# Thirteen operations change places in the VectorE, ScalarE and GpSimd streams of a gated delta-rule layer

### Which function is being tuned?

```python
def step(St, inp):                      # one token, per head: St is 128 x 128
    qt, kt, vt, gt, bt = inp
    St = St * jnp.exp(gt)[..., None]
    err = jnp.einsum('bhk,bhkv->bhv', kt, St)
    St = St + bt[..., None, None] * kt[..., None] * (vt - err)[..., None, :]
    ot = jnp.einsum('bhk,bhkv->bhv', qt, St)
    return (St, ot)
...
h = _rmsnorm(x, norm1_w)
q = _short_conv(h @ wq, conv_q).reshape(bsz, seq, H, HD)      # 4 taps, then silu; k and v alike
...
g = (h @ f_a @ f_b).reshape(bsz, seq, H, HD) + dt_bias.reshape(H, HD)
g = -jnp.exp(A_log)[:, None] * jax.nn.softplus(g)
beta = jax.nn.sigmoid(h @ b_w)
o = _kda(q, k, v, g, beta)              # l2 norms of q and k, then the scan of step
gate = (h @ g_a @ g_b).reshape(bsz, seq, H, HD)
og = o * jax.nn.sigmoid(gate)
og = og * jax.lax.rsqrt(jnp.mean(og * og, axis=-1, keepdims=True) + EPS)
x = x + (og * onorm_w).reshape(bsz, seq, P) @ wo
h2 = _rmsnorm(x, norm2_w)
return x + jax.nn.silu(h2 @ w1) * (h2 @ w3) @ w2
...
x = _layernorm(x + attention(x))
x = _layernorm(x + ternary_ffn(x))
```

### Which lines change?

Only the order of calls in the slots of three engines differs. On VectorE the additions and softplus parts of the ahead slots and the operations of the levels change places with each other; `residual` now stands ahead of `one_minus_p(2)`, `level_kq(2)` ahead of `turn_x(1)`, `level_kq(4)` ahead of `copy_low(4)`, `level_kq(6)` behind `copy_low(0)` and `scaled_v` ahead of `level_kq(0)`. On ScalarE `copy_xt(5)` and the second `decay_ln` come earlier. On GpSimd `zero_x`, `first_q` and `key_norms` come earlier and `first_x` later. No instruction is added, removed or resized, and TensorE's stream is the same.

```diff
--- before.py
+++ after.py
@@ -946,10 +946,10 @@
                     decay_exp(a)
                 if back:
                     copy_x(b)
+                    copy_xt(5, b)
                 if ahead:
                     decay_exp(a + 1)
                 if back:
-                    copy_xt(5, b)
                     minus_last_p(b)
                 if ahead:
                     decay_exp(a + 2)
@@ -959,10 +959,12 @@
                     square_z(o)
                 if back:
                     copy_xt(6, b)
+                if ahead:
+                    decay_ln(a // GROUP, 1)
+                if back:
                     copy_k(b)
                     copy_u0(b)
                 if ahead:
-                    decay_ln(a // GROUP, 1)
                     decays(a)
                 if back:
                     copy_state(b)
@@ -1213,11 +1215,11 @@
                 a = (t // GROUP + 1) * GROUP
                 if back:
                     one_minus_p(3, b)
+                    level_kq(4, b)
                 if last:
                     y_add(l, 1)
                 if back:
                     copy_low(4, b)
-                    level_kq(4, b)
                     turn_x(3, b)
                 if outp:
                     gated_output(o)
@@ -1238,45 +1240,47 @@
                     taps(2, f)
                 if ahead:
                     decay_x(a)
-                if back:
-                    level_kq(6, b)
                 if middle:
                     copy_low(0, m)
+                if back:
+                    level_kq(6, b)
                 if ahead:
                     decay_x(a + 1)
                     decay_x(a + 2)
                 if middle:
+                    scaled_v(m)
+                if ahead:
+                    decay_exp1(a // GROUP, 0)
+                if middle:
                     level_kq(0, m)
                 if ahead:
                     decay_x(a + 3)
-                    decay_exp1(a // GROUP, 0)
                 if middle:
-                    scaled_v(m)
                     first_level(m)
                 if ahead:
                     decay_exp1(a // GROUP, 1)
                 if middle:
                     copy_low(1, m)
-                    level_kq(1, m)
                 if ahead:
                     decay_soft(a // GROUP, 0)
+                if middle:
+                    level_kq(1, m)
                 if outp:
                     output_squares(o)
                 if middle:
                     one_minus_p(1, m)
+                    copy_low(2, m)
                 if ahead:
                     decay_soft(a // GROUP, 1)
                 if middle:
-                    copy_low(2, m)
+                    level_kq(2, m)
                     turn_x(1, m)
-                    level_kq(2, m)
                 if outp:
                     y_add(o, 0)
+                if back:
+                    residual(b)
                 if middle:
                     one_minus_p(2, m)
-                if back:
-                    residual(b)
-                if middle:
                     level_kq(3, m)
                     copy_low(3, m)
                     turn_x(2, m)
@@ -1395,20 +1399,20 @@
                 b, o, l = t - 1, t - 2, t - 3
                 if outp:
                     level(2, o)
+                    zero_x(o)
                     level(3, o)
                     level(4, o)
-                    zero_x(o)
                 if back:
                     first_k(b)
+                    first_q(b)
                 if outp:
                     level(5, o)
                 if back:
-                    first_q(b)
-                    first_x(b)
+                    key_norms(b)
                 if outp:
                     level(6, o)
                 if back:
-                    key_norms(b)
+                    first_x(b)
                     level(0, b)
                     level(1, b)
                 if last:
```

### Where does the old version spend its time?

One profiled execution on the slowest core, in us unless ns is written; L12 is line 12 of the kernel. 1 busy time (PEld: TensorE's weight loads), 2 busy tenths in 40 slices (PEclk: granted clock), 3 DMA queues, 4 the chain that ended last, 5 costly groups with the idle time before them and its releaser, 6 DMA issues. The chain is left out here.

```text
span 571.8 us, 26949 instructions; the slowest of 8 cores (563.1 to 571.8 us)
## 1 busy us (share of the span) xinstructions
PE 504.3 (88%) x11568; PEld 420.3 (74%) x11568; DVE 390.4 (68%) x1026; ACT 288.5 (50%) x703; POOL 232.5 (41%) x320
## 2 busy tenths in 40 slices
PE   6978889979897989898899798999888989998995
PEld 5866767768786877776788576777777767787883
DVE  1866868948787879777788687868686864523344
ACT  3732545846555566754555378645455544441110
POOL 3041554426454552454556235454545455310000
PEclk9876999969999999899999999999899998999998
DMA  6994011120212111211121100112010000000000
GB/s 165 280 293 120 3 32 57 30 69 30 68 32 77 32 58 31 67 32 59 39 76 34 58 6 28 59 31 84 8 63 9 18 24 3 3 1 2 0 1 18
DMA packets 23542, 30.03 MB, mean 53 GB/s; under 512 B 4672, under 2 KB 16000, under 8 KB 23424
## 3 DMA queue, kind: packets, MB, share of 16 engines
q1 hardware_dynamic: 23424, 28.31, 16.5%
HBM read 28.04 MB, written 0.26 MB: 50 GB/s over the span
## 5 line engine op out<-in xcount | busy, mean ns | idle before, releaser
L1351 POOL TENSOR_TENSOR ksuf<-ksuf,totals 128x256 f32<-128x256 f32 x96 | 68.3, 712 | 198.3 <-PE bank L430 198.3
L1065 DVE SCALAR_TENSOR_TENSOR conv<-bank,conv_all,conv 128x253 f32<-128x253 f32 (+2 forms) x288 | 124.7, 474 | 9.9 <-ACT conv L793 2.3
L376 PE MATMUL bank<-hT,w_qkv 128*128 128x256 f32 x384 | 105.1, 420 | 2.3 <-issue 2.3
L1112 DVE TENSOR_TENSOR kq<-kq,totals 128x512 f32<-128x512 f32 x96 | 73.5, 766 | 17.9 <-PE bank L430 17.7
L376 PEld LDWEIGHTS bank<-hT,w_qkv 128*128 128x128 f32 x384 | 75.1, 205 | 11.5
L430 PE MATMUL bank<-kq,ksuf 128*32 128x32 f32 (+2 forms) x2944 | 68.3, 207 | 4.6 <-issue 3.9
L430 PEld LDWEIGHTS bank<-kq,ksuf 128*32 128x32 f32 (+1 forms) x2944 | 52.7, 117 | 25.3 <-issue 21.8
L793 ACT ACTIVATE conv<-bank,conv_all 128x256 f32<-128x256 f32 x96 | 40.1, 471 | 48.7 <-PE bank L376 48.1
L483 PE MATMUL bank<-X_low,IP_low 32*32 32x16 f32 x2048 | 31.5, 181 | 16.3 <-issue 11.0
L838 ACT ACTIVATE X_low<-bank 128x64 f32<-128x64 f32 x64 | 14.3, 224 | 61.8 <-PE bank L483 61.6
L449 PE MATMUL bank<-X_low,low 32*32 32x16 f32 x2048 | 31.2, 182 | 15.9 <-issue 7.3
(11 more groups left out here) (158 smaller groups left out, 1019.7 us busy)
## 6 DMA issues: line engine op xcount, KB each, us to landing
w_qkv<-in_w_qkv SPq DMA_DIRECT2D x48, 256.0 KB, 3.9
w_o<-in_wo SPq DMA_DIRECT2D x16, 256.0 KB, 2.8
w<-in_w SPq DMA_DIRECT2D x3, 1024.0 KB, 12.5
g_b<-in_g_b SPq DMA_DIRECT2D x16, 128.0 KB, 2.3
f_b<-in_f_b SPq DMA_DIRECT2D x12, 128.0 KB, 4.1
gate_T<-in_gate SPq DMA_DIRECT2D x1, 704.0 KB, 14.4
up_T<-in_up SPq DMA_DIRECT2D x1, 704.0 KB, 11.0
down_T<-in_down SPq DMA_DIRECT2D x1, 640.0 KB, 10.3
```

The costliest lines, as they stand in the source:

```text
L376: mm = pe.matmul(PJ[i % 2][:, e * S:(e + 1) * S], w_qkv[:, s % 2, i, k, e * HD:(e + 1) * HD], hT[:, k, :], start=(k == 0), stop=(k == KD - 1))
L1065: op = dve.scalar_tensor_tensor(out=acc, in0=PJ[i % 2][:, e * S:(e + 1) * S - back], scalar=conv_all[:, i, head, TAPS - 1 - back:TAPS - ba ...
L1112: dve.tensor_tensor(view, view, tot.unsqueeze(1).unsqueeze(3).to_broadcast([P, 2, r, m]), ALU.mult).then_inc(kq_up, 1)
L1351: pool.tensor_tensor(view, view, right.unsqueeze(2).to_broadcast([P, right.shape[1], m]), ALU.mult).then_inc(ks_up, 1)
```

### What were the times without the change?

| | |
|---|---|
| time, median of 3 (lowest to highest) | 572.96 us (570.34 to 588.32) |
| the profiled execution's own time; its span on the slowest core | 573.6 us; 571.8 us |
| spans of the eight cores | 563.1 to 571.8 us |
| granted TensorE clock, mean of each core | 0.944 to 0.959 |
| TensorE busy | 504.3 us, 88% of the span |
| VectorE busy | 390.4 us, 68% |
| ScalarE busy | 288.5 us, 50% |
| GpSimd busy | 232.5 us, 41% |
| TensorE busy from 264 to 293 us (one ordinary slot) | 26.40 of 29.00 us |
| TensorE busy from 322.4 to 355 us (a slot with the decays ahead) | 27.16 of 32.60 us |

### What was expected?

The prediction took TensorE to bound the kernel where the change acts, busy 26.40 of the 29.00 us of an ordinary slot. It summed 573 plus 1 to 2, less up to 1, to 574 us, range 568 to 579.

### What happened to the run time?

Change in run time: +1.1%.

The changed kernel takes 581.21 us (median of 6), the kernel before, timed beside it, 575.47 us. The ratio is 1.0109 with a 95% interval of 1.0067 to 1.0151: 1.1% slower, some 6 us. The ratio is taken over executions in which no die was slowed: one of the changed kernel's six took 614.68 us with the cores of one die at clocks of 0.796 to 0.816. The profiled execution took 580.5 us, its cores span 568.0 to 578.7 us at granted clocks of 0.939 to 0.962.

The account below looks back on a forecast made before the run.

Parts of the forecast that it names:

- level 4's decay: On VectorE, placed ahead of its copy: claimed to leave the transpose behind it some 2 us before TensorE wants it.
- most of the reordering happens in slack: Engines other than TensorE: reordering them can take away or add a few waits, with most of it in slack.
- GpSimd's moves: Three moves on GpSimd, claimed to fill gaps in which it waits for TensorE anyway.
- The swap of the residual and the second one_minus_p: VectorE, ordinary slots: one_minus_p ends about 0.3 us after TensorE could start; at most 4.5 us lost, 1 to 2 counted.
- a gap in that same group of matmuls: Unexplained "issue" gap on TensorE behind one_minus_p, 14 times and 11.0 us in all, that could partly absorb an earlier stall.
- The ahead slots: Three slots: one wait of 0.7 us goes, others of similar size come; net -1 to +1 us in all.

### Why was the prediction wrong?

**What was forecast.** 574 us, 568 to 579, within noise of the kernel before: 1 to 2 us lost to one swap, nothing else of note. Measured were 581.21 us and a ratio of 1.0109 (1.0067 to 1.0151). Of the 7 us between 574 and 581, 2.5 us are the kernel before itself, which took 575.47 us beside the changed one where the forecast started from 573; the rest is the cost of the change.

**The main cause.** It is VectorE's new order in the 13 ordinary slots: four moves, of which the forecast named one, as free, and the other three not at all. With them alone, everything else as before, the kernel is 1.60% slower (1.09 to 2.11%), which is the whole loss. Of the four, moving level 4's decay of keys and queries ahead of the addition to y and of level 4's masked copy is the one that is slower by itself beyond its interval, by 0.69% (0.32 to 1.05%), about 4 us. Level 2's decay ahead of the transpose makes 0.29% (-0.03 to 0.62%), the scaling of the values ahead of level 0's decay 0.19% (-0.20 to 0.58%), level 6's decay behind a copy 0.09% (-0.35 to 0.54%). By what path these moves lengthen the kernel stays open.

**The step that failed.** The forecast said of level 4's decay that the transpose behind it stays ahead of TensorE by some 2 us, and that most of the reordering happens in slack, so it costs nothing. The first half is nearly true: with that move alone the transpose ended 1.5 us ahead of the matmul that waits for it. The conclusion is false: the move alone costs 0.69% and the four together 1.60%. Slack ahead of the next semaphore was taken for the whole price of a move. What carries the cost instead is not found. Two things were looked at:

- VectorE and GpSimd running beside each other. Before, the addition to y ran beside GpSimd's level 4, which took 0.63 us; with VectorE's level 4 decay released by the same matmuls it took 1.13 us. The Trainium skill, "GPSIMD Engine Reference", Specifications, says that GpSimd shares its SBUF interfaces with VectorE and meets contention from VectorE instructions with two SBUF inputs. The trace agrees: the decay reads two SBUF tensors and stretches GpSimd's operation by 0.50 us, the addition to y reads a PSUM bank, one SBUF tensor and a column of factors and does not. This contention was there before the change as well. Counted over the eight cores of the kernel before, 17 of GpSimd's 96 key decays on a core began while VectorE's decay ran and took 1.13 us on average; 29 began first and took 0.69 us, and then VectorE's took 1.10 us instead of 0.69. With level 4's decay moved alone the 17 became 30, one more in each ordinary slot; with level 2's decay moved alone the 29 became 43. After the whole change GpSimd's key decays take 836 ns each instead of 712, and GpSimd is busy 245.0 us instead of 232.5. That any of this reaches TensorE is not shown.
- What TensorE does between its waits. With level 4's decay moved alone the trace shows no new semaphore wait (2.0 us for one_minus_p, as before). The gaps that no semaphore explains, averaged over the eight cores from the first to the last gated output, sum to 26.2 us before, 28.7 us with that move, and 29.8 us with all four. But the kernels that were not clearly slower have 26.0 to 28.8 us, so 28.7 does not set that move apart, and the changed kernel itself has 24.7 us of them and 13.9 us of semaphore waits, against 9.5 us of such waits before. A gap of 1.03 us in one slot with level 4's decay moved looks like the cost in a comparison of two timelines. It is not: it ends before either engine's decay of that level begins, and ahead of the same matmul the kernel with GpSimd's moves alone has up to 1.11 us and the kernel before up to 0.76 us, by core.

**The clock goes with a part of the four moves' cost.** With the four moves alone the mean granted clock over the cores of the timed runs was 0.9422, against 0.9507 for the kernel before beside it, and the mean span 576.9 against 570.5 us. Within the runs of one kernel, a core whose clock is lower by 0.01 spans 4.5 us more (least squares over the cores of all kernels timed). By that, as an estimate, the clock goes with 0.0085 / 0.01 x 4.5 = 3.8 of the 6.4 us; which of the two brings the other about it does not tell. It is not what makes level 4's move slow: there the clock is 0.9508 against 0.9518, some 0.5 us by the same estimate, and the mean span 572.2 against 569.9 us. Of the single moves the earlier scaling of the values shows it most, 0.9475 against 0.9518, and that kernel is not measurably slower. Nor is a lower clock seen in the changed kernel itself: over the cores of its profiled execution the mean is 0.950, and 0.951 in that of the kernel before. Why the order of VectorE's work should go with a lower clock of TensorE no run here tells.

**What was right.** The swap of the residual and the second one_minus_p: forecast 0.3 us of wait in each slot and 1 to 2 us in all. The trace shows waits of mostly 0.39 us, and alone the swap costs 0.31% (-0.01 to 0.63%), 1.8 us. The size came right in good part by luck, for the reason given, a gap in that same group of matmuls that absorbs the wait, is not what the traces show. Of the 14 gaps and 11.0 us that the forecast read off, which belong to the inverse products of all levels, three gaps and 2.5 us stand in this product, and with the swap alone the wait grew by 4.5 us on the slowest core while the sum of such gaps stayed (26.2 and 26.0 us). It is not the main cause: with all of the change but this swap the kernel is still 1.22% slower (0.71 to 1.73%). The ahead slots: forecast -1 to +1 us, alone 0.9984 (0.9945 to 1.0024), -0.9 us. TensorE waits there 1.07 us for a transpose that it did not wait for before, and 0.49 and 0.23 us for two others, in place of 0.7 us for one_minus_p and part of a wait of 1.6 us. GpSimd's moves: forecast free, alone 1.0015 (0.9980 to 1.0051).

**What stays open.** The parts add up to 1.60 + 0.31 + 0.15 - 0.16 = 1.90%, and together they measure 1.09% (0.67 to 1.51%), so they overlap or the intervals carry the difference. The four single moves add up to 1.26% where they measure 1.60% together. How the order of VectorE's work reaches TensorE without a semaphore wait is not settled. Contention and the measured slowness go together when level 4's decay moves, but level 2's move brings about as many new meetings of the two engines and makes GpSimd as much busier (238.9 against 238.7 us), at less than half the price, which its interval does not separate from none. A version with level 4's decay early but GpSimd kept from running beside it was not tried.

### What carries over to other kernels?

Where two engines are released by the same matmuls, look at what each runs first: here an addition from PSUM on VectorE left GpSimd undisturbed, and a multiply with two SBUF inputs did not. Whether keeping them apart saves time was not measured. Don't price a reordering by the semaphore waits alone: here the waits that were easy to see (eleven or twelve, some 4 us) cost 0.3%, and moves that made next to no wait cost 1.6%. Before a gap in one slot is called the effect of a change, look for the same instruction in the other cores and in kernels of the old speed. When many small moves are made at once, time them in halves before explaining the trace, for the most visible new wait was not the cause.

### What did the runs show of the hardware?

- GpSimd's multiply of 128x256 float32 takes 0.63 us beside VectorE's addition from PSUM. Beside VectorE's multiply of 128x512 with two SBUF inputs the one that begins second is the slow one, even by 0.04 us: GpSimd's takes 1.13 us and VectorE's 0.69, or GpSimd's 0.64 and VectorE's 1.15.
- TensorE shows gaps of 0.2 to 3.2 us inside runs of small matmuls that nothing in the profile explains, 24.7 to 29.8 us in all between the first and the last gated output, 4 to 5% of the span. They do not stand just anywhere: on 88 cores of eleven profiled executions all 3,101 of them stand ahead of the same 62 of the 11,568 matmuls, often 125 to 127 matmuls apart (with their weight loads some 252 instructions). In one core such a place has a gap and in another none, and the lengths differ. Their sum differs between executions of kernels that are not clearly apart in speed by up to 2.8 us.
- Cores that run the same program at the same time differ by up to 11 us in span (568.0 to 578.7 us in the changed kernel), and the longer spans go mostly with the lower granted clocks: 0.962 on the shortest, 0.941 on the longest.
